# A three-attention kernel whose background work is ordered by a planner: chains forced by their own unit's need, queries ahead of projections, context transposes later

## The chip, the core and the metric

The kernel runs on one core of one Trainium2 chip. The metric is the device time of one execution in microseconds (us). TensorE multiplies, VectorE and ScalarE empty its banks and do the arithmetic between, GpSimd (POOL) does small and slow elementwise work, and SyncE (SP) issues every DMA of this kernel.

## What is computed

Two blocks follow each other on 2048 rows of width 256, with 16 heads of 16 columns and softmax in full precision. Cut to what matters:

```python
# block 0: the rows in two halves x0, x1 of 1024, with shift, scale and gate from two context rows
x0 = x0 + g * mha(mod(ln(x0)));  x1 = x1 + g * mha(mod(ln(x1)))         # each half on itself
x  = x + g * concat(attend(q(x0), k(x1), v(x1)), attend(q(x1), k(x0), v(x0))) @ proj
x  = x + g * mlp(mod(ln(x)))                                            # 256 -> 1024 -> 256, gelu
# block 1
x = layernorm(x + mha(x, x, x, mask));  x = layernorm(x + mha(x, ctx, ctx))   # ctx has 1601 rows
x = layernorm(x + relu(x @ w1 + b1) @ w2 + b2)
```

With the mask of these inputs the block-1 self-attention has effectively 512 keys; the kernel finds that on the device (four counts and a flag) and then runs its `fast_plan`.

## The kernel before

The rows are four chunks of 512. An attention **unit** is one chunk of queries with four heads (`hg`, a quarter of the 16) over all the keys that the chunk sees. Units are numbered 0 to 63 in the order of time:

| units | attention | chunks | key tiles of 128 | steps |
|---|---|---|---|---|
| 0 to 15 | block 0, own half | 0, 1, 2, 3 | 8 | 16 |
| 16 to 31 | block 0, other half | 2, 3, 0, 1 | 8 | 16 |
| 32 to 43 and 48 to 51 | block 1, self | 2, 3, 0, then 1 | 4 | 8 |
| 44 to 47 and 52 to 63 | block 1, context | 2, then 3, 0, 1 | 13 | 26 |

A **step** is one key tile for one pair of head pairs: four score matmuls (line 1266), two exponentials on ScalarE (line 1480), and every second step four matmuls with the values (line 1312). "Step 18.07" is step 7 of unit 18. While a unit is worked off, the score maxima of the next one are found for its softmax: matmuls at line 1287 into one of three PSUM banks (`take_m`), a reduction on VectorE (line 1549), and at the end `fin_a` and `fin_b`, which turn the maxima into 16 rows and send them by DMA into the query tile (`QS<-mr`). The maxima of a unit begin about nine steps ahead of it, at step .07 of the 16-step units and at .01 of the 8-step ones, and they read the queries in `QS`.

Everything else is **background**: chains of small pieces, one piece at most a step, each with a least number of steps since the piece before it. The pieces are: `stats` and `xnorm` (VectorE), `xt` (transposes, line 1360, from the tile `xn` or from `x`), `qk` (a projection half, line 1371; two of them make queries or keys), `v` (a pair of value tiles, line 1383; two per chunk), `split` and `split_end` (four GpSimd operations that write a projection as three bf16 parts), `split_out` and `split_in` (one DMA to a scratch in DRAM and six back into `QS` or `KS`), `ctx_load` (a chunk of the context into `xn`), `hid` (line 1407) and `mout` (line 1418) of an MLP (eight and two a chunk), and `out` (the output projection of a chunk, line 1395, after `norm_b`, `norm_in` and `norm_c`, which divide the heads' outputs by their sums on VectorE, by DMA and on GpSimd, line 1821). All background banks come from the same three as those of the maxima. SP issues its DMAs in the order of the plan, and waits in that order.

The planner (`attention`, `bg_step`, `bg_until`) writes that order down; nothing is chosen on the chip. A chain goes to `urgent` or to `lazy`, `lazy` with the number of the unit at which it is due. At the first unit of a chunk, before the maxima of that unit begin, `bg_until` is called with the unit's number. It runs pieces with no regard to their distances while anything is left in `urgent`, anything in `lazy` is due, or a chain has been begun at all (`cur`). The unit's own queries must be written by then.

```python
def bg_until(k):
    while urgent or any(d <= k for d, _ in lazy) or (cur and k >= 0):
        bg_step(True)
```

## Time and profile before

| | |
|---|---|
| median of three runs | 2401.0 us (2389.87 to 2401.66) |
| the profiled execution | 2393.27 us, its span 2391.5 us |
| busy: TensorE, VectorE, ScalarE, GpSimd | 86%, 66%, 53%, 20% of the span |
| mean granted clock of TensorE | 0.907 of full |
| first exponential of unit 0 | 129.8 us |

Busy shares are means over stages with different limits, so the rows below go by stretches of units. A stretch begins with its first unit's first exponential, found by counting the exponentials in their order (two a step). The granted clock is 1.00 at 2.4 GHz and 0.50 at 1.2 GHz; a value between is a mean over time at both.

### The profile page before, as it was taken

To read this page: it belongs to the slowest core of one execution; us is meant where nothing else is said; L and a number is where in the kernel's file an instruction comes from. 1 tells how busy PE (TensorE), PEld (TensorE's weight loads), DVE (VectorE), ACT (ScalarE), POOL (GpSimd) and SP (SyncE) were. 2 spreads that over 40 slices of the span, in tenths; PEclk is the share of its full clock that TensorE was granted. 3 is DMA by queue.
4 is the path that set the end of the run, shared out by engine and by line. 5 is a ranking of instruction groups with operands and counts; after the bars stand their busy time and mean duration, and the time that the engine had idled before them with its cause. 6 is when DMAs were issued, how large, how long until landed. Compare 5 with 4: busy or idle time off the path is not lost.

```text
span 2391.5 us, 33818 instructions
## 1 busy us (share of the span) xinstructions
PE 2054.4 (86%) x12890; PEld 801.9 (34%) x12890; DVE 1569.2 (66%) x2867; ACT 1265.0 (53%) x2390; POOL 472.5 (20%) x464
## 2 busy tenths in 40 slices
PE   4699979897898999879995957999799999999975
PEld 2423222232232353433532422232234334434424
DVE  3478969685676839547472526887666996796703
ACT  1036656464444647535772725368524785585560
POOL 0013323334122121213021223020303102101100
PEclk7669989898788999999997979699979999999988
DMA  7615222533026020234115232011201102000000
GB/s 147 121 49 107 70 60 70 112 93 80 6 67 114 28 43 25 56 67 87 30 31 105 57 89 62 8 43 19 64 6 39 33 6 57 12 6 13 12 15 11
DMA packets 97306, 126.66 MB, mean 53 GB/s; under 512 B 25294, under 2 KB 81983, under 8 KB 92015
## 3 DMA queue, kind: packets, MB, share of 16 engines
q1 hardware_dynamic: 97134, 124.42, 22.8%
q8 instruction: 103, 1.69, 0.3%
q14 instruction: 69, 0.56, 0.1%
HBM read 89.95 MB, written 24.74 MB: 48 GB/s over the span
## 4 chain that ended last, share of the span: by engine, by line
PE 65%; DVE 12%; DMA 6%; ACT 6%; issue 4%; SPq 3%; POOL 3%; POOLq 0%; ACTq 0%; DVEq 0%
PE ps L1312 18%; PE ps L1266 16%; PE ps L1287 13%; DVE mx L1549 6%; PE ps L1418 5%; PE ps L1371 4%; PE ps L1407 3%; SPq L1078 3%; ACT PT L1480 3%; PE ps L1395 2%; PE ps L1383 2%; DMA QS<-scr 2%; DMA scr<-S 1%; PE ps L1360 1%; ACT big L1522 1%
## 5 line engine op out<-in xcount | busy, mean ns | idle before, releaser
L1480 ACT ACTIVATE PT<-ps 128x512 f32<-128x512 f32 (+1 forms) x2112 | 1098.2, 603 | 707.5 <-PE ps L1266 702.0
L1549 DVE TENSOR_REDUCE mx<-ps 128x1 f32<-128x512 f32 x2048 | 1282.6, 683 | 285.5 <-PE ps L1287 282.7
L1287 PE MATMUL ps<-KS,QS 49*128 49x512 bf16 x2048 | 549.8, 410 | 172.1 <-DVE mx L1549 84.9
L1266 PE MATMUL ps<-QS,KS 51*128 51x512 bf16 (+3 forms) x4224 | 623.0, 392 | 8.1 <-DMA QS<-mr 7.5
L1312 PE MATMUL ps<-PT,Vt 128*32 128x512 f32 (+1 forms) x4224 | 591.7, 632 | 0.0
L1287 PEld LDWEIGHTS ps<-KS,QS 49*128 49x128 bf16 x2048 | 149.7, 95 | 782.7 <-DVE mx L1549 527.3
L1266 PEld LDWEIGHTS ps<-QS,KS 51*128 51x128 bf16 (+3 forms) x4224 | 212.2, 97 | 272.8 <-ACT PT L1480 87.4
L1788 POOL CAST nm<-nm 128x16 bf16<-128x16 f32 x64 | 12.6, 197 | 782.9 <-DVE nm L1562 782.7
L1312 PEld LDWEIGHTS ps<-PT,Vt 128*32 128x32 f32 (+1 forms) x4224 | 85.0, 109 | 151.5 <-issue 147.7
L1407 PE MATMUL ps<-XT,big 128*128 128x256 f32 x512 | 123.1, 392 | 1.9 <-ACT big L1522 1.0
L1418 PE MATMUL ps<-big 128*128 128x256 f32 x512 | 114.6, 382 | 7.8 <-ACT big L1522 5.5
L1371 PE MATMUL ps<-XT,wA 128*128 128x512 f32 (+1 forms) x216 | 110.5, 641 | 7.3 <-ACT XT L1494 2.4
L1407 PEld LDWEIGHTS ps<-XT,big 128*128 128x128 f32 x512 | 96.4, 194 | 35.7 <-ACT big L1522 12.4
L1418 PEld LDWEIGHTS ps<-big 128*128 128x128 f32 x512 | 96.0, 190 | 28.6 <-ACT big L1522 7.5
L1806 POOL CAST S<-xn 128x1024 bf16<-128x1024 f32 (+1 forms) x25 | 25.2, 1007 | 355.8 <-issue 257.9
L1485 ACT COPY Oe<-ps 128x512 f32<-128x512 f32 x64 | 38.4, 601 | 95.4 <-PE ps L1312 95.3
L1649 DVE TENSOR_TENSOR xn<-ps,G 128x512 f32<-128x512 f32 x24 | 16.5, 691 | 108.5 <-PE ps L1418 90.4
L1395 PE MATMUL ps<-wP,OD 128*128 128x256 f32 x256 | 63.7, 405 | 20.2 <-DVE OD L1638 13.9
L1522 ACT ACTIVATE big<-ps,colb 128x256 f32<-128x256 f32 x96 | 39.3, 472 | 76.2 <-PE ps L1407 76.0
L1360 PE MATMUL ps<-identF,xn 128*128 128x128 f32 (+1 forms) x162 | 30.2, 343 | 52.6 <-DMA xn<-in_ctx 38.9
L1653 DVE TENSOR_TENSOR x<-ps,x 128x512 f32<-128x512 f32 x24 | 16.6, 692 | 84.7 <-PE ps L1418 54.1
L1830 POOL TENSOR_TENSOR x<-x,xn 128x512 f32<-128x512 f32 x24 | 30.5, 1269 | 175.7 <-DVE xn L1649 175.7
...
## 6 DMA issues: line engine op xcount, KB each, us to landing
scr<-S SPq DMA_DIRECT2D x28, 768.0 KB, 3.6
...
ON<-Oe SPq DMA_DIRECT2D x256, 32.0 KB
...
```

Source lines behind the costliest of these rows:

```text
L1078: eng.dma_start(dst, src, allow_slow_non_contiguous=True).then_inc(S[name], 16)
L1266: z = eng.matmul(ps[0:w, it.bank[j], :], KS[lo:hi, part, pr, col:col + w], QS[lo:hi, part, u.qs, pr, :], start=part == 0, stop=part == 1 a ...
L1287: return eng.matmul(mbank(it)[:, 0:w], QS[lo:lo + MR, 0, u.qs, pr, 128 * it.tq:128 * it.tq + 128], KS[lo:lo + MR, 0, pr, it.lo:it.hi], sta ...
L1312: z = eng.matmul(ps[32 * j:32 * j + 32, 7, :], Vt[0:w, vt, lo:lo + 32], PT[0:w, it.pt * 4 + j, :], start=it.i == 0, stop=it.i == len(u.kts ...
L1360: z = eng.transpose(mbank(it)[:, 128 * t:128 * t + w], src[0:w, t, 128 * it.a:128 * it.a + 128], identF[0:w, 0:w])
L1371: z = eng.matmul(mbank(it)[:, 0:it.cols], wA[:, a, lo:lo + 128], XT[it.buf][:, a, 0:it.cols], start=a == 0, stop=a == 1)
L1395: z = eng.matmul(mbank(it)[:, 256 * t:256 * t + 256], OD[:, a, lo:lo + 128], wP[:, a, :], start=a == 0, stop=a == 1)
L1407: z = eng.matmul(mbank(it)[:, 256 * i:256 * i + 256], w1[:, a, lo:lo + 128], XT[0][:, a, 256 * it.hf:256 * it.hf + 256], start=a == 0, sto ...
L1418: z = eng.matmul(mbank(it)[:, 256 * t:256 * t + 256], HT[:, hc, 128 * t:128 * t + 128], w2[:, hc, :], start=hc == 0, stop=hc == 7)
L1480: eng.activation(PT[0:w, it.pt * 4 + 2 * it.pp + j, :], ps[0:w, it.bank[j], :], ACT.Exp, scale=0.25).then_inc(S["exp_done"], 1)
L1522: z = eng.activation(HT[:, hc, :], mbank(it)[:, 256 * i:256 * i + 256], ACT.Relu if it.relu else ACT.Gelu_apprx_tanh, bias=colb[:, it.bc + ...
L1549: eng.tensor_reduce(out=mx[:, u.b, c, it.i:it.i + 1], in_=mbank(it)[:, 0:it.hi - it.lo], axis=AX.X, op=ALU.max).then_inc(S["max_done"], 1)
```

## The change

Every chain now has a due unit. `bg_until(k)` forces only chains that are due by `k`, and a chain already begun only if it is due itself (`due`). A chunk's query chain stands ahead of the output projection of the chunk just finished, and when a chunk ends, a projection still pending from the chunk before is forced out (`at["out"]`) before the new chunk's division (`norm`) is queued. The distance between a context load and its transposes is eight steps for four. Some due numbers in the first phase fall from 99 to 16.

```diff
         def norm(ob):
             hold = {}
+            while at["out"]:
+                bg_step(True)
+            at["out"] = 1
...
         def do_out(c, gate, gbi):
+            at["out"] = 0
...
                     if urgent:
-                        cur.extend(urgent.pop(0)[1])
+                        due[0], chain = urgent.pop(0)
                     elif lazy:
-                        cur.extend(lazy.pop(min(range(len(lazy)), key=lambda i: (lazy[i][0], i)))[1])
+                        due[0], chain = lazy.pop(min(range(len(lazy)), key=lambda i: (lazy[i][0], i)))
                     else:
                         return
+                    cur.extend(chain)
...
         def bg_until(k):
-            while urgent or any(d <= k for d, _ in lazy) or (cur and k >= 0):
+
+            while any(d <= k for d, _ in urgent + lazy) or (cur and due[0] <= k):
                 bg_step(True)
...
-            return ([(0, load), (0, lambda: need_kv("ca")), (4, lambda: do_xt("ctx", 4, 0, cols))]
+            return ([(0, load), (0, lambda: need_kv("ca")), (8, lambda: do_xt("ctx", 4, 0, cols))]
...
             if c == 0:
-                return [out_l0(0, 0), q_l0(2, 0, 0)], []
+                return [(8, q_l0(2, 0, 0)), (9, out_l0(0, 0))], []
...
                 if c == 2:
-                    return [out_l0(2, 1) + [(0, lambda: gate_bias(2, I["L0_xattn_mlp_fc2_b"]))], q_l0(0, 0, 1)], [
+                    return [(24, q_l0(0, 0, 1)), (25, out_l0(2, 1) + [(0, lambda: gate_bias(2, I["L0_xattn_mlp_fc2_b"]))])], [
                         (28, mlp0(2))]
...
                 o = out_l1(c, "ca")
-                return [x_q(3, 1, "ca"), o] if c == 2 else [x_q(1, 1, "ca"), o] if c == 3 else [o], [(99, mlp1(c))]
+                q = {2: [(52, x_q(3, 1, "ca"))], 3: [(60, x_q(1, 1, "ca"))]}.get(c, [])
+                return q + [(99, o)], [(99, mlp1(c))]
```

No arithmetic changes, and no instruction's size. The line numbers of the engines' code are three higher in the changed kernel. Where the pieces go, by step:

| pieces | before | after |
|---|---|---|
| queries for unit 8: split_in | 6.03 | 5.00 |
| keys and values of chunks 0 and 1, block 0, other half | 10.04 to 11.03 | 9.09 to 10.10 |
| keys and values of chunk 2 | all at 18.07 | 18.07 to 18.11 |
| queries for unit 24, MLP of chunk 2 | to 22.03, to 22.07 (nine pieces at 22.07) | to 21.00, 21.09 to 22.04 |
| MLP of chunk 3 | to 26.07 (nine at 26.07) | 25.09 to 26.04 |
| first context chunk: load, transposes | 27.04, 27.08 | 27.02, 27.10 |
| context chunk 1: load, transposes | 33.05, 34.01 (whole chain there) | 33.05, 34.05 |
| context chunk 2: load, transposes | 34.01, 34.05 | 35.02, 36.02 |
| queries for unit 40 and output of chunk 2 | all at 38.01 | 37.03 to 37.07, split_in at 38.01 |
| MLP of chunk 1, with the loads of the next MLP weights | 36.02 to 37.05 | 39.06 to 41.01 |
| queries for unit 44 | projections 40.06, 40.07; split_in 41.07 | projections 41.07, 42.00; split_in 42.01 |
| output of chunk 3, block 1 self | 41.04 | 42.02 |

**Place one**, GpSimd at steps 4.01 to 5.00; `rs` is a layernorm's scale, `nm` the maxima, `big` the mask count, `S` and `xn` the split, `OD` the division, `x` the residual. Before, and then after:

```order
L1788 CAST nm<-nm 128x16
L1790 TENSOR_TENSOR nm<-nm 128x16
L1859 TENSOR_SCALAR big<-big 128x512
L1862 TENSOR_TENSOR big<-big 128x512
L1821 TENSOR_TENSOR OD<-ON,OD 128x1024
L1859 TENSOR_SCALAR big<-big 128x512
L1862 TENSOR_TENSOR big<-big 128x512
L1830 TENSOR_TENSOR x<-x,xn 128x512
L1833 TENSOR_TENSOR x<-x,GBt 128x512
L1830 TENSOR_TENSOR x<-x,xn 128x512
L1833 TENSOR_TENSOR x<-x,GBt 128x512
```

```order
L1791 CAST nm<-nm 128x16
L1793 TENSOR_TENSOR nm<-nm 128x16
L1862 TENSOR_SCALAR big<-big 128x512
L1865 TENSOR_TENSOR big<-big 128x512
L1809 CAST S<-xn 128x2x512
L1811 TENSOR_TENSOR xn<-xn,S 128x1024
L1816 CAST S<-xn 128x2x512
L1818 TENSOR_TENSOR S<-xn,S 128x2x512
L1824 TENSOR_TENSOR OD<-ON,OD 128x1024
L1862 TENSOR_SCALAR big<-big 128x512
L1865 TENSOR_TENSOR big<-big 128x512
L1833 TENSOR_TENSOR x<-x,xn 128x512
```

The four operations of the query split now stand ahead of the division by which the output projection waits.

**Place two**, TensorE at the end of step 18.05 to step 18.08; `KS,QS` are maxima, `QS,KS` scores, `PT,Vt` values, `identF,xn` transposes, `XT,wA` and `wA,XT` the projections of keys and values. Before, and then after:

```order
L1287 MATMUL ps<-KS,QS 128x512 x2
L1312 MATMUL ps<-PT,Vt 32x512 x4
L1266 MATMUL ps<-QS,KS 128x512 x8
L1360 MATMUL ps<-identF,xn 128x128 x8
L1371 MATMUL ps<-XT,wA 128x512 x4
L1383 MATMUL ps<-wA,XT 128x256 x8
L1287 MATMUL ps<-KS,QS 128x512 x4
L1312 MATMUL ps<-PT,Vt 32x512 x4
L1287 MATMUL ps<-KS,QS 128x512 x2
L1266 MATMUL ps<-QS,KS 128x512 x4
L1343 MATMUL ps<-identB,nm 32x128
L1266 MATMUL ps<-QS,KS 128x512 x4
```

```order
L1290 MATMUL ps<-KS,QS 128x512 x2
L1315 MATMUL ps<-PT,Vt 32x512 x4
L1269 MATMUL ps<-QS,KS 128x512 x8
L1290 MATMUL ps<-KS,QS 128x512 x4
L1315 MATMUL ps<-PT,Vt 32x512 x4
L1363 MATMUL ps<-identF,xn 128x128 x8
L1290 MATMUL ps<-KS,QS 128x512 x2
L1269 MATMUL ps<-QS,KS 128x512 x4
L1346 MATMUL ps<-identB,nm 32x128
L1374 MATMUL ps<-XT,wA 128x512 x2
L1269 MATMUL ps<-QS,KS 128x512 x4
L1290 MATMUL ps<-KS,QS 128x512 x2
```

Transposes, keys and values of chunk 2 stood ahead of the first maxima of unit 20 (the four at L1287), and stand behind them, a piece at a time.

**Place three**, SP's DMAs from unit 40's to unit 42's rows; `ON<-Oe` and `dd<-Oe` are a unit's outputs, `wA` the query weights of the context attention, `big` the MLP weights, `scr` the scratch of the split. Before, and then after:

```order
L1078 DMA dd<-Oe 32x1x64
L1078 DMA wA<-in_L_xattn_ca_qw 128x2x256
L1078 DMA QS<-mr 2x8x128 x2
L1078 DMA scr_r<-dd 128x64
L1078 DMA OD<-scr_r 128x1x512 x2
L1078 DMA ON<-Oe 16x512 x4
L1078 DMA dd<-Oe 32x1x64
L1078 DMA QS<-mr 2x8x128 x2
L1078 DMA scr<-S 128x6x512
L1078 DMA QS<-scr 16x4096
```

```order
L1081 DMA ON<-Oe 16x512 x4
L1081 DMA dd<-Oe 32x1x64
L1081 DMA GBt<-in_L_xattn_b 128x256
L1081 DMA G<-in_L_xattn_g 128x256
L1081 DMA G<-in_L_xattn_be 128x256
L1081 DMA big<-in_L_xattn_w 128x2x1024
L1081 DMA big<-in_L_xattn_w 128x8x256
L1081 DMA QS<-mr 2x8x128 x2
L1081 DMA wA<-in_L_xattn_ca_qw 128x2x256
L1081 DMA scr<-S 128x6x512
L1081 DMA QS<-scr 16x4096
L1081 DMA QS<-scr 32x4096
```

The weights of the next MLP (two loads of 1 MB) now stand right ahead of the maxima rows of unit 42 and of the weights of unit 44's queries.

## Rows read from the trace of the kernel before

**Rows 1.** Windows: one unit with no background work: units 7, 23 and 39.

```profile
core 0: us, PE busy (x) PEld busy (x) DVE busy (x) ACT busy (x) POOL busy (x), PEclk, DMA share, GB/s
355.70:378.10 22.40, 21.60 (x165) 6.32 (x162) 21.26 (x37) 16.92 (x34) 5.65 (x6) 1.00 0.17 55
906.40:927.80 21.40, 20.80 (x165) 6.58 (x162) 20.25 (x35) 16.91 (x34) 0.41 (x2) 1.00 0.03 8
1439.40:1450.90 11.50, 10.90 (x84) 3.29 (x82) 10.28 (x18) 8.90 (x18) 0.47 (x3) 1.00 0.05 13
```

**Rows 2.** Timeline of TensorE: pieces (start, us, instructions, idle before and its releaser).

```profile
733.64 1.09 PE L1360 MATMUL ps<-identF,xn 128*128 128x128 f32 x8
...
1240.45 1.98 PE L1371 MATMUL ps<-XT,wA 128*128 128x512 f32 x4
...
1249.84 3.72 PE L1395 MATMUL ps<-wP,OD 128*128 128x256 f32 x16
...
869.54 7.14 PE L1418 MATMUL ps<-big 128*128 128x256 f32 x32 [1.59 <-ACT big L1522]
```

**Rows 3.** Windows: units 4 to 6, and unit 6 alone.

```profile
257.90:355.70 97.80, 79.23 (x519) 24.25 (x516) 71.25 (x125) 53.26 (x103) 32.13 (x29) 0.88 0.25 67
316.40:355.70 39.30, 25.35 (x165) 6.68 (x162) 21.95 (x37) 16.99 (x34) 9.53 (x9) 0.74 0.40 91
```

**Rows 4.** Timeline of TensorE: the wait in unit 6.

```profile
337.94 1.01 PE L1287 MATMUL ps<-KS,QS 49*128 49x512 bf16 x3 [12.80 <-issue]
```

**Rows 5.** Timeline of GpSimd: first operation of the split, and the division.

```profile
311.10 1.04 POOL L1806 CAST S<-xn 128x1024 bf16<-128x1024 f32 x1 [13.45 <-issue]
...
315.54 2.14 POOL L1815 TENSOR_TENSOR S<-xn,S 128x1024 bf16<-128x1024 f32 x1
...
394.09 2.35 POOL L1821 TENSOR_TENSOR OD<-ON,OD 128x1024 f32<-128x1024 f32 x1 [4.79 <-DMA OD<-scr_r]
```

**Rows 6.** Windows: units 8 to 11, unit 17, units 18 and 19.

```profile
378.10:515.20 137.10, 123.36 (x744) 41.84 (x741) 103.58 (x195) 75.00 (x141) 53.39 (x47) 0.91 0.40 96
686.10:722.90 36.80, 34.01 (x205) 11.98 (x202) 26.52 (x53) 20.04 (x38) 14.22 (x14) 1.00 0.37 114
722.90:790.60 67.70, 55.96 (x358) 19.00 (x355) 45.54 (x86) 36.02 (x69) 13.15 (x13) 0.87 0.51 89
```

**Rows 7.** Timeline of TensorE: unit 18, first maxima of unit 20, first scores of unit 19.

```profile
745.47 0.39 PE L1287 MATMUL ps<-KS,QS 49*128 49x512 bf16 x2 [0.16 <-DMA QS<-scr]
...
766.50 1.89 PE L1266 MATMUL ps<-QS,KS 51*128 51x512 bf16 x8 [7.48 <-DMA QS<-mr]
```

**Rows 8.** Windows: units 20 to 23, 24 to 31, and 29 to 30.

```profile
790.60:927.80 137.20, 127.79 (x816) 55.97 (x813) 90.74 (x167) 83.42 (x158) 24.21 (x26) 0.96 0.14 32
927.80:1226.40 298.60, 268.09 (x1681) 118.04 (x1677) 174.16 (x317) 179.76 (x327) 59.10 (x62) 0.98 0.25 53
1126.10:1207.40 81.30, 75.77 (x467) 38.42 (x469) 41.42 (x76) 57.86 (x96) 15.59 (x17) 1.00 0.18 40
```

**Rows 9.** Timeline of TensorE: the waits for the context, units 27 and 34.

```profile
1074.03 1.94 PE L1360 MATMUL ps<-identF,xn 128*128 128x128 f32 x8 [13.38 <-DMA xn<-in_ctx]
...
1270.02 1.94 PE L1360 MATMUL ps<-identF,xn 128*128 128x128 f32 x8 [11.13 <-DMA xn<-in_ctx]
```

**Rows 10.** Windows: units 34 and 35, unit 38, units 42 and 43.

```profile
1258.40:1332.70 74.30, 45.15 (x230) 18.99 (x228) 27.83 (x57) 20.36 (x39) 14.80 (x15) 0.79 0.46 95
1388.60:1439.40 50.80, 24.94 (x116) 10.38 (x114) 16.32 (x34) 10.09 (x19) 15.06 (x12) 0.70 0.40 104
1482.80:1546.70 63.90, 49.87 (x222) 11.79 (x219) 44.30 (x84) 17.79 (x34) 6.77 (x8) 0.60 0.17 30
```

**Rows 11.** Timeline of TensorE: output projection in unit 38, first maxima of unit 44.

```profile
1400.66 6.35 PE L1395 MATMUL ps<-wP,OD 128*128 128x256 f32 x16 [5.77 <-DMA wP<-in_L_xattn_sa_ow]
...
1494.27 0.41 PE L1335 MATMUL ps<-KS,QS 49*128 49x65 bf16 x8 [11.00 <-issue]
```

**Rows 12.** The page's DMA issues (KB, us to landing), and SP's timeline in unit 42.

```profile
scr<-S SPq DMA_DIRECT2D x28, 768.0 KB, 3.6
...
1482.43 2.65 SPq L1078 DMA_DIRECT2D QS<-scr  x6
```

36 lines of the change are left out of this document (16 added, 20 removed).

## The prediction

> **What bounds the kernel now.** I read first the windows of units that carry no background work [rows 1]. In unit 7 TensorE is busy 21.6 of 22.4 us and VectorE 21.3; in unit 23 it is 20.8 and 20.3 of 21.4; in the short unit 39 it is 10.9 and 10.3 of 11.5. Both engines are full, so a bare unit has no hole in which a background piece could lie: a piece's TensorE time is paid wherever it stands, forced or spread. What a new order can change is only what comes on top: waits of TensorE, and the stretches of half clock behind them.
>
> So I price each stretch as its time, less its bare units, less its pieces, and call the rest the leftover. The pieces come from the timeline [rows 2]: transposes 1.09, a projection half 1.98 (a pair of value tiles is the same count of work, and I take the same), an output projection 3.72, a quarter of an MLP 7.14. A query chain is then 5.1, keys with values 9.0, an MLP 29.7. The pieces' numbers do not change, so only leftovers are compared. The profiled execution took 2393.3, 0.3% under the median of 2401.0; the sum is made against 2393.3.
>
> **What a chain leaves over where nothing is late.** Unit 17 carries keys, values and queries (13.0): 36.8 - 21.4 - 13.0 = 2.4 [rows 6]. Units 4 to 6 leave 97.8 - 67.2 - 8.8 = 21.8; less unit 6's wait and its half clock (below, 16.9) that is 4.9 for one query chain and one output projection [rows 3, 4]. I take 3.5 a chain, between 2.4 and 4.9.
>
> **Units 4 to 6, gain 17.** TensorE waits 12.8 us in unit 6 for the queries of unit 8 [rows 4], whose DMAs are issued at step 6.03 while the maxima want them at 6.07. The unit is 39.3 - 22.4 = 16.9 over bare, so the half clock behind the wait (mean 0.74) costs 4.1 [rows 1, 3]. After the change the DMAs stand at 5.00, 23 steps ahead of 6.07 at 1.4 us each, over 30 us: the wait cannot remain. What is late next: place one of the order has the split ahead of the division, 311.1 to 317.7 on GpSimd and then 2.35 [rows 5], 9.0 from a piece placed at 4.08, with the projection at 5.00, eight steps or 11.2 us later. That is hidden by 1 to 2 us; I book 1 for it, and up to 5 at the low end. Leftover after: 3.5 + 1 = 4.5 against 21.8.
>
> At this place a page of the Trainium skill, "TensorE: Matmul & The Clock Gate" (terms), prices throttled time at itself times one less the granted share. The mean of 0.74 over 39.3 us makes about 20 us of half clock, so by the page the clock cost would be 10 and not 4.1; the row is lower, since TensorE stood still for 12.8 of that time. By the page the gain here would be about 23 and the predicted total 6 less.
>
> **Units 8 to 11, gain 9.** Leftover before: 137.1 - 89.6 - 26.8 = 20.7 (queries, output, two times keys and values) [rows 1, 6]. The chain that was forced at 10.07 because it had been begun is spread; three chains leave 10.5, and 1 for the division: 11.5.
>
> **Units 18 and 19, a loss of 6.5.** Place two. Before, keys and values of chunk 2 were run at 18.07, from 733.6, and the queries of unit 20 had landed when they were done at 745.5: only 0.16 of waiting [rows 2, 7]. The wait had been filled. Now the maxima stand first, so TensorE waits from about 733.6 to 745.5, 11.8 us, with the 4.1 of clock behind it, and the chain follows in the half clock, where transposes take 1.94 for 1.09 [rows 2, 9]; I take 3 for that, a third of its 9.0. With 3.5 for the chain that is 22.4. Gone is the 7.48 wait at 766.5 for the maxima rows of unit 19, whose DMAs stood in SP's queue behind the keys' [rows 7]. Leftover before: 67.7 - 42.8 - 9.0 = 15.9 [rows 6].
>
> **Units 20 to 23, gain 2.7.** Leftover before: 137.2 - 85.6 - 38.5 = 13.1 [rows 8]. An MLP with an output, spread as it will be, stands in units 29 and 30: 81.3 - 42.8 - 33.4 = 5.1, and more in truth since unit 30 prepares a short unit; I take 7. With a query chain 10.5. Nine forced pieces at 22.07 did not leave much over, so spreading them cannot give much.
>
> **Units 24 to 31, gain 2.4.** The first context transposes wait 13.4 us [rows 9]. They move four steps of 1.34 (21.4 over 16) away from a load that stands two steps earlier and still behind the same DMAs; I count the distance alone, 5.4, and 1 of clock: 6.4. The rest of the stretch (298.6 in all [rows 8]) keeps its leftover but for the MLP of chunk 3 and the keys behind it, which were forced and are spread: 4 more, from 7 for a spread MLP with its output and 3.5 for a chain against what unit 22's like left.
>
> **Units 34 to 43, gain 13.5.** Three terms.
> Units 34 and 35: 74.3 - 23.0 - 18.0 = 33.3 [rows 10], of which TensorE stands still 29.2 (74.3 less 45.15). The first wait is 11.1 [rows 9]; four steps at 1.44 (11.5 over 8) take 5.7 of it, 5.4 stay with 2 of clock, the second is covered by eight steps, and two chains leave 2.4 each: 12.2. Gain 21.
> Unit 38: 50.8 - 11.5 - 8.8 = 30.5, TensorE still 25.9 [rows 10]. The queries of unit 40 still land late, as split_in stays at 38.01. But the second half of the split no longer waits behind a residual that waited 5.8 for weights [rows 11] (7 with the operation itself), and three steps (4) stand between. 25.9 - 11 = 15, with 4 of clock 19. Gain 11.5.
> Units 42 and 43: place three. VectorE is busy 44.3 of 63.9 [rows 10], unit 42 holding the maxima of a long unit. TensorE waits 11.0 [rows 11] for queries whose second projection stood at 40.07. Now it stands at 42.00, one step ahead of the maxima. From it to landing: the copy 0.8, the split 6.6, the scratch 3.6, the six loads from 1482.4 to 1494.3, 11.8 [rows 5, 11, 12]: 22.8, less a step, 21. That is 10 more. The output projection and its layernorm fall into the stretch in which VectorE is full: 4. The query weights stand behind 2 MB of MLP weights; the like cost 5.8 at the output projection [rows 11]: 5. Loss 19.
>
> Sum: 17.3 + 9.2 - 6.5 + 2.7 + 2.4 + 13.5 = 38.6, and 2393.3 - 38.6 = 2354.7. Since the profiled execution lay a little under the median, I name 2357. Units 50 and 51 shift by some steps; a few hidden MLP pieces leave a stretch in which VectorE is full, 0 to 2, booked at nothing. Head, units 12 to 17 and the tail after 52 are the same instructions in the same order.
>
> **Bounds of the unknown costs.** A spread chain: 2.4 to 4.9, on nine chains +10 or -12. The division at four places: 0 to 5 each, -16. Unit 42: from no more than the 10 to 30 in all, +9 or -11. The clock: the page's half, +6 to +15. So gains from about 5 to 65.
>
> **The rivals.**
> Forecast, 0.60: the waits for queries and context go, a third of it comes back in units 18 and 42; 2357.
> More comes back in the queues, 0.17: the division is late at units 5, 9, 21 and 25 by up to 5, unit 42 costs 30, and a split_in that waits on SP holds the next unit's maxima rows as it did at 766.5 [rows 7]. For it: both engines' queues are in order and the query chain is now put ahead on both. Against: 23 steps of room. 2393 less 10 to 20: 2378. The skill's page "DMA: Bandwidth & Descriptors" (anatomy of one DMA) says that any semaphore wait happens on the issuing sequencer before dispatch, which is that queueing; the 7.48 us agree.
> Chains cost nothing where they are free, and the clock stays up, 0.13: leftovers at unit 17's 2.4 and context waits gone: 2330.
> Slower, 0.06: the three banks. A forced chain ran its pieces one behind another; spread, each takes a bank from the maxima, and VectorE's next reduction waits for ScalarE to empty it. 33 pieces were forced (2 in unit 10, 4, 9, 9, 5 and 4 in 18, 22, 26, 34, 38). If each spread piece costs 1.2 us more than I take, the gain is nil, and from 1.6 the kernel is slower beyond the bound: about 2410 at 1.7. Against: unit 17's seven pieces left 2.4 in all. A page of the Trainium skill, "TensorE: Matmul & The Clock Gate" (a second HAM failure mode), says that micro-idle time between groups that cycle through PSUM banks makes the clock fall back and rise; the trace disagrees where pieces are spread, in units 29 and 30, at 1.00 [rows 8].
> No change, 0.04: gain and loss cancel, 2393.
>
> **How the numbers follow.** What a measurement of this kernel can tell from no change is about 0.5%, 12 us. Faster takes the forecast, the free chains, and nearly two thirds of the queue case: 0.84. Same: 0.10. Slower: 0.06. The range 2327 to 2388 leaves out the slow case, the cancelled one and the ends of the outer two; the forecast's own is 2338 to 2376.
>
> **What the profile after would show.** Unit 6 at 22 to 25 us with no wait for QS. At 18.07 a wait of about 12 for QS<-scr that was 0.16, and none for QS<-mr at unit 19. Context waits of about 7 in unit 27 and 5 in unit 34, none for chunk 2. Unit 38 still waiting for queries, 10 to 15. Unit 42's wait near 21. The forecast is wrong if output projections wait on GpSimd, if unit 42 waits over 30, or if the units with a spread MLP (21 and 22, 25 and 26) leave over more than 10 a pair.

## The result, and the profile after

The changed kernel takes 2385.0 us (median of 11 runs, 2380.4 to 2391.8), the kernel before 2394.7 on the same chip (median of 11, 2387.8 to 2402.4): a ratio of 0.9958, 95% interval 0.9941 to 0.9975. It is 10 us faster, not the 39 that the prediction's sum gave, and 28 above the 2357 that it named. The profiled executions took 2393.3 before and 2381.9 after, 11.4 apart.

Windows of the changed kernel, cut as those of before (the second column is the length of the stretch, then the busy time of each engine, the granted clock and the DMA share). In order: units 4 to 6, unit 6, units 8 to 11, 18 and 19, 20 to 23, 24 to 31, 34 to 38, 39 to 43, and 50 to 52:

```profile
core 0: us, PE busy (x) PEld busy (x) DVE busy (x) ACT busy (x) POOL busy (x), PEclk, DMA share, GB/s
255.30:335.40 80.10, 73.73 (x519) 23.49 (x516) 70.75 (x125) 53.16 (x103) 32.27 (x29) 1.00 0.30 82
313.00:335.40 22.40, 21.62 (x165) 6.32 (x162) 21.25 (x37) 16.92 (x34) 5.65 (x6) 1.00 0.17 55
357.80:485.70 127.90, 115.35 (x744) 39.29 (x741) 104.34 (x195) 74.51 (x142) 53.75 (x47) 0.99 0.45 105
689.20:759.20 70.00, 53.89 (x358) 18.59 (x355) 45.49 (x86) 36.14 (x69) 13.14 (x13) 0.88 0.49 86
759.20:899.60 140.40, 127.96 (x816) 54.81 (x813) 91.15 (x167) 93.89 (x165) 24.23 (x26) 0.96 0.14 32
899.60:1204.10 304.50, 276.92 (x1681) 119.73 (x1677) 174.33 (x317) 190.40 (x335) 59.08 (x62) 0.95 0.24 52
1236.10:1364.80 128.70, 88.46 (x505) 31.87 (x503) 63.09 (x119) 48.38 (x91) 29.66 (x30) 0.84 0.47 92
1364.80:1529.70 164.90, 125.03 (x633) 51.21 (x630) 82.78 (x157) 69.11 (x118) 27.84 (x28) 0.78 0.15 40
1705.10:1851.70 146.60, 127.85 (x666) 52.58 (x664) 92.69 (x182) 50.77 (x98) 32.47 (x27) 0.81 0.17 38
```

Three stretches of the kernel before that were not shown above, units 34 to 38, 39 to 43 and 50 to 52:

```profile
1258.40:1439.40 181.00, 122.95 (x640) 59.48 (x638) 67.91 (x133) 71.70 (x121) 38.06 (x36) 0.83 0.37 80
1439.40:1546.70 107.30, 90.87 (x497) 25.97 (x494) 78.61 (x143) 45.81 (x87) 19.10 (x21) 0.76 0.16 37
...
1722.50:1864.80 142.30, 120.78 (x667) 51.17 (x664) 92.61 (x182) 50.83 (x99) 31.98 (x27) 0.88 0.19 41
```

Against [rows 3, 6, 8] this gives the account of the two executions:

| stretch | before | after | gain | gain forecast |
|---|---|---|---|---|
| units 4 to 6 | 97.8 | 80.1 | 17.7 | 17.3 |
| units 8 to 11 | 137.1 | 127.9 | 9.2 | 9.2 |
| units 18 and 19 | 67.7 | 70.0 | -2.3 | -6.5 |
| units 20 to 23 | 137.2 | 140.4 | -3.2 | 2.7 |
| units 24 to 31 | 298.6 | 304.5 | -5.9 | 2.4 |
| units 34 to 43 | 288.3 | 293.6 | -5.3 | 13.5 |
| units 50 to 52 | 142.3 | 146.6 | -4.3 | 0 |
| all else | | | 5.5 | 0 |

The last line is scatter: the instructions there are the same in the same order. It is 11.4 less the sum of the others. The head (129.8 us to the first exponential before, 126.2 after) and units 12 to 17 (207.7 and 203.5) gain 7.8, and the rest gives 2.3 back. The lines above it carry scatter too, which the experiments below show where they repeat a plan. The plan of before took 67.7, 67.7 and 63.8 in units 18 and 19 in three kernels, and 288.3, 291.3 and 293.5 in units 34 to 43. That of the changed kernel took 127.9 to 130.1 in units 8 to 11.

TensorE's waits of over 2.4 us between units 18 and 43 after. (Outside, units 14, 15, 50 and 63 have waits of over 5 us too, as long as before within 0.5.) In order: first maxima of unit 20; first maxima behind the statistics in unit 21; context transposes in unit 27; scores of unit 29; maxima rows' transposes in unit 29; first maxima of unit 36; output projection and first maxima of unit 40; second query projection of unit 44, and its first maxima. In brackets stands the idle time before the row, and what ended it:

```profile
712.21 1.01 PE L1290 MATMUL ps<-KS,QS 49*128 49x512 bf16 x3 [13.83 <-DMA QS<-scr]
...
806.47 0.61 PE L1290 MATMUL ps<-KS,QS 49*128 49x512 bf16 x1 [5.50 <-DVE mx L1552]
...
1044.56 1.94 PE L1363 MATMUL ps<-identF,xn 128*128 128x128 f32 x8 [7.20 <-DMA xn<-in_ctx]
...
1091.76 1.04 PE L1269 MATMUL ps<-QS,KS 51*128 51x512 bf16 x4 [3.14 <-DMA QS<-mr]
...
1118.80 0.27 PE L1346 MATMUL ps<-identB,nm 128*32 128x128 bf16 x1 [2.42 <-POOL nm L1793]
...
1256.60 1.01 PE L1290 MATMUL ps<-KS,QS 49*128 49x512 bf16 x3 [20.02 <-DMA QS<-scr]
...
1335.69 6.12 PE L1398 MATMUL ps<-wP,OD 128*128 128x256 f32 x16 [8.42 <-DMA wP<-in_L_xattn_sa_ow]
1349.43 1.01 PE L1290 MATMUL ps<-KS,QS 49*128 49x512 bf16 x3 [6.64 <-DMA QS<-scr]
...
1442.29 3.75 PE L1374 MATMUL ps<-XT,wA 128*128 128x512 f32 x4 [6.91 <-DMA wA<-in_L_xattn_ca_qw]
1471.66 0.41 PE L1338 MATMUL ps<-KS,QS 49*128 49x65 bf16 x8 [22.42 <-issue]
```

The 12.80 of unit 6 [rows 4] is gone, and so is the wait for the second context chunk [rows 9]. Unit 27 waits 7.20 where it waited 13.38. The wait of 22.42 is that forecast for unit 42 (21). The longest of the others, 20.02 in unit 34, no step of the prediction had, nor the 8.42 in unit 37.

What holds TensorE at 806 shows on GpSimd: the product of gate and bias of the MLP (L1854) waits 5.68 for its load, and the inverse deviations (L1797, L1800) stand behind it in the same queue:

```profile
801.70 1.26 POOL L1854 TENSOR_TENSOR GBt<-GBt,G 128x512 f32<-128x512 f32 x1 [5.68 <-DMA GBt<-in_L_xattn_mlp_fc_b]
803.05 0.23 POOL L1797 TENSOR_SCALAR rs<-mv 128x4 f32<-128x4 f32 x1
803.36 1.04 POOL L1800 TENSOR_TENSOR rs<-rs,mh 128x4 f32<-128x4 f32 x1
```

VectorE waits for them 3.69 us with the reductions of maxima behind:

```profile
804.43 1.38 DVE L1586 TENSOR_SCALAR xn<-x,mv,rs 128x256 f32<-128x256 f32 x4 [3.69 <-POOL rs L1800]
805.73 0.68 DVE L1552 TENSOR_REDUCE mx<-ps 128x1 f32<-128x512 f32 x1
```

And the stretch that follows runs at half clock (windows ahead of, and in, that stretch):

```profile
788.20:804.70 16.50, 12.23 (x81) 5.29 (x81) 10.53 (x24) 8.93 (x17) 7.80 (x9) 1.00 0.72 130
804.70:814.90 10.20, 8.43 (x36) 2.34 (x37) 6.20 (x13) 2.17 (x5) 0.22 (x1) 0.50 0.01 2
```

The sequence is: a load not landed, GpSimd held, then VectorE, then TensorE, then the clock. SP issued this load at 791.9, and GpSimd was free for the product at 796.0. Before, the load was issued at 803.6, and the product came only at 819.8, with no wait:

```profile
819.79 1.27 POOL L1851 TENSOR_TENSOR GBt<-GBt,G 128x512 f32<-128x512 f32 x1
```

The query chain's statistics stood behind it there, and those of the MLP came at 850.0.

### The profile page after: what moved, and what is told of

Its sections match the earlier page's. It is cut to its first block, busy times and chain, and to the rows that moved or that the text cites. A ratio compares the mean times of both kernels' runs of the same rounds, so it can differ in the third digit from the quotient of the medians.

```text
span 2380.0 us, 33831 instructions
## 1 busy us (share of the span) xinstructions
PE 2047.6 (86%) x12890; PEld 795.7 (33%) x12890; DVE 1568.6 (66%) x2867; ACT 1285.6 (54%) x2406; POOL 473.2 (20%) x464
## 4 chain that ended last, share of the span: by engine, by line
PE 63%; DVE 13%; ACT 7%; DMA 6%; issue 5%; SPq 3%; POOL 3%; POOLq 0%; ACTq 0%; DVEq 0%
PE ps L1315 18%; PE ps L1269 15%; PE ps L1290 12%; DVE mx L1552 7%; PE ps L1421 5%; PE ps L1374 4%; PE ps L1410 3%; SPq L1081 3%; ACT PT L1483 3%; DMA QS<-scr 2%; PE ps L1386 2%; PE ps L1398 2%; DMA scr<-S 2%; DVE st L1575 1%; ACT big L1525 1%
## 5 line engine op out<-in xcount | busy, mean ns | idle before, releaser
L1374 PE MATMUL ps<-XT,wA 128*128 128x512 f32 (+1 forms) x216 | 109.0, 631 | 10.6 <-DMA wA<-in_L_xattn_ca_qw 7.4
L1410 PEld LDWEIGHTS ps<-XT,big 128*128 128x128 f32 x512 | 96.4, 195 | 41.9 <-ACT big L1525 17.3
L1797 POOL TENSOR_SCALAR rs<-mv 128x4 f32<-128x4 f32 x29 | 6.6, 227 | 316.8 <-DVE mv L1580 316.7
L1398 PEld LDWEIGHTS ps<-wP,OD 128*128 128x128 f32 x256 | 51.8, 208 | 37.8 <-issue 24.0
```

What stands on the lines that cost most here:

```text
L1374: z = eng.matmul(mbank(it)[:, 0:it.cols], wA[:, a, lo:lo + 128], XT[it.buf][:, a, 0:it.cols], start=a == 0, stop=a == 1)
L1398: z = eng.matmul(mbank(it)[:, 256 * t:256 * t + 256], OD[:, a, lo:lo + 128], wP[:, a, :], start=a == 0, stop=a == 1)
L1410: z = eng.matmul(mbank(it)[:, 256 * i:256 * i + 256], w1[:, a, lo:lo + 128], XT[0][:, a, 256 * it.hf:256 * it.hf + 256], start=a == 0, sto ...
```

## The experiments

Fourteen kernels. Times are medians; each ratio is to the kernel before on the same chip. They ran on five chips, so their ratios compare them better than their times. Where a stretch is given, it is from the profiled execution.

**The rule alone.** In the changed kernel, outputs stand ahead of queries again (shown for chunk 0; likewise for the others in block 0) and the context transposes at 4 steps:

```diff
-                return [(8, q_l0(2, 0, 0)), (9, out_l0(0, 0))], []
+                return [(9, out_l0(0, 0)), (8, q_l0(2, 0, 0))], []
...
-            return ([(0, load), (0, lambda: need_kv("ca")), (8, lambda: do_xt("ctx", 4, 0, cols))]
+            return ([(0, load), (0, lambda: need_kv("ca")), (4, lambda: do_xt("ctx", 4, 0, cols))]
```

> The due times alone: each chain forced only by its own unit, but output projections still ahead of queries and context transposes still 4 steps behind their load. Theory A (a forced chain had filled a wait, so the rule by itself only uncovers waits; the gains came from the new order of queries): units 4 to 6 stay near the 97.8 us of before and units 8 to 11 within 5 of 137; unit 18 as in the changed kernel, 70 for units 18 and 19; the whole within 6 us of before, 2389 to 2401. Theory B (forcing itself was the cost, and spreading is the gain): units 20 to 23 and 34 to 43 fall by 3 or more each, the whole at 2385 or less. If neither, and units 34 to 43 carry the 5 us loss alone, the rule is the loss: over 2400.

2422.7 us, ratio 1.0114 (1.0093 to 1.0136): the rule by itself is a loss of over 1%. Units 4 to 6 stay at 96.9; units 18 and 19, 20 to 23 and 50 to 52 are dearer than before by 4, 6 and 8:

```profile
723.30:795.00 71.70, 55.74 (x356) 19.10 (x354) 45.41 (x86) 36.13 (x69) 13.14 (x13) 0.86 0.48 84
795.00:938.50 143.50, 129.80 (x816) 55.56 (x813) 90.92 (x167) 94.22 (x165) 24.21 (x26) 0.95 0.13 31
...
1738.20:1888.20 150.00, 131.58 (x667) 52.71 (x664) 92.72 (x182) 50.79 (x99) 31.86 (x27) 0.78 0.17 37
```

Theory B is out: in the old order, spreading gains nothing in these stretches. Theory A has the direction, but the loss is over 20 us larger than its band allows. Units 34 to 43 take 288.4, as before, so the third reading, that they carry the loss, is out too. They show what the forced chain had covered: with nothing forced, TensorE waits 20.04 in unit 34 for the queries of unit 36, a wait that the kernel before does not have.

```profile
1294.48 1.01 PE L1290 MATMUL ps<-KS,QS 49*128 49x512 bf16 x3 [20.04 <-DMA QS<-scr]
```

**The order alone.** The same due numbers and queries ahead, but every urgent chain forced as before, and 4 steps:

```diff
-            while any(d <= k for d, _ in urgent + lazy) or (cur and due[0] <= k):
+            while urgent or any(d <= k for d, _ in lazy) or (cur and k >= 0):
```

> The new order alone: queries ahead of output projections, but all urgent chains still forced at each chunk and context transposes 4 steps behind their load. Theory A: units 4 to 6 fall to 80 and units 8 to 11 by about 6 to 9, unit 18 keeps the 67.7 of before with units 18 and 19, units 34 to 43 stay at 288 since their chains are forced as before; units 20 to 31 show what the order costs in the queues. If the loss there (3.2 and 5.9 in the changed kernel) is the order's, the whole is 2394.7 - 27 + 9 = 2377; if it is the rule's, 2368. Theory B (forcing is the cost): the gain at units 4 to 11 is there but the rest is as before, 2368 too, and then the 9 us come from the rule.

2387.7 us, ratio 0.9961 (0.9947 to 0.9974): all that the whole change gains. Units 4 to 6 take 80.1; units 8 to 11 stay at 137.1, and the rule alone left them at 138.3, so their 9.2 need both. With the order alone TensorE waits 7.15 in unit 10 for the maxima rows, with the rule alone 3.44 for queries; the changed kernel has neither wait. Order alone, then rule alone:

```profile
474.67 1.89 PE L1269 MATMUL ps<-QS,KS 51*128 51x512 bf16 x8 [7.15 <-DMA QS<-mr]
...
458.41 1.01 PE L1290 MATMUL ps<-KS,QS 49*128 49x512 bf16 x3 [3.44 <-DMA QS<-scr]
```

Units 24 to 31 take 306.3 and 34 to 43 293.5. The whole is over 10 above what either theory gave (2377 and 2368): units 20 to 31 take 9 more than before and units 34 to 43 take 5 more, of which up to 5 each can be scatter.

**The distance.** The changed kernel with the context transposes at 4 steps:

```diff
-            return ([(0, load), (0, lambda: need_kv("ca")), (8, lambda: do_xt("ctx", 4, 0, cols))]
+            return ([(0, load), (0, lambda: need_kv("ca")), (4, lambda: do_xt("ctx", 4, 0, cols))]
```

> The changed kernel with the context transposes back at 4 steps behind their load. This brings the query chain of unit 32 from step 28.15 back to 28.07, and the MLP of chunk 1 back to units 37 and 38, half of it forced. Theory A (the distance cost more than it gave, through what it pushed back): unit 27 waits 12 to 13 again instead of 7, 5 us more; units 28 to 31 lose their queue waits, 4 to 6 us less; units 34 to 43 go from 293.5 to about 285, unit 42 falling from 68 to near 55 with no MLP ahead of its queries; in all 5 to 9 us below the changed kernel, near 2377. Theory B (the distance is the part that gains): unit 27 up 6 and unit 34 up by 10 without a return elsewhere, 2395 or more.

2386.0 us, ratio 0.9958 (0.9944 to 0.9972): no difference from the changed kernel. Unit 27 takes 47.5 instead of 40.4, as both theories had it; units 28 to 30 take 119.7 instead of 121.2, so A's queue waits there hardly fell; units 34 to 43 take 288.9 instead of 293.5. Seven lost and six returned: the distance is neither the gain nor the loss, and the whole lies between the two theories (2377 and 2395).

**The first part alone.** From unit 16 on the forcing rule, output order and distance of before:

```diff
+            while any(d <= k for d, _ in urgent + lazy) or (cur and due[0] <= k) or (at["all"] and (urgent or cur)):
...
         def fast():
+            at["all"] = True
```

> Only the first part (units 0 to 15) takes the new order and the due times; from unit 16 on the chains are forced as before, outputs ahead, context transposes at 4 steps. Theory A (all of the gain stands at units 4 to 11, and the sum of what follows is a loss of 15 to 20): 17.7 + 9.3 = 27 below before, about 2368, and 17 below the changed kernel. Theory B (the gain of units 4 to 11 is given back later whatever the later order, or the later stretches cost by chance): 2380 or more, with units 18 to 52 again some 10 above before.

2372.9 us, ratio 0.9893 (0.9849 to 0.9937), 12 below the changed kernel (16 by the ratios). Theory A: units 0 to 15 hold the gain, and what follows costs some of it back. Units 16 to 52, here, in the changed kernel, and before:

```profile
619.40:1844.30 1224.90, 1065.09 (x6486) 420.46 (x6483) 767.82 (x1410) 653.41 (x1215) 249.22 (x242) 0.91 0.23 52
```

```profile
613.80:1851.70 1237.90, 1070.21 (x6485) 417.93 (x6483) 766.88 (x1410) 673.70 (x1230) 249.65 (x242) 0.90 0.23 51
```

```profile
645.50:1864.80 1219.30, 1058.87 (x6486) 419.04 (x6483) 767.31 (x1410) 652.63 (x1215) 248.87 (x242) 0.91 0.23 52
```

The first and the last of these have the same instructions in the same order and differ by 5.6. The later part of the change costs 13 to 19 us.

**The gate times bias** moved from the output projection of chunk 2 to the end of the key chain before it.

```diff
-            urgent.extend([(20, out_l0(3, 0) + [(0, crs_start)]), (20, kv_l0(3, 1, 1)), (24, kv_l0(2, 1))])
+            urgent.extend([(20, out_l0(3, 0) + [(0, crs_start)]), (20, kv_l0(3, 1, 1)), (24, kv_l0(2, 1) + [(0, lambda: gate_bias(2, I["L0_xattn_mlp_fc2_b"]))])])
...
-                    return [(24, q_l0(0, 0, 1)), (25, out_l0(2, 1) + [(0, lambda: gate_bias(2, I["L0_xattn_mlp_fc2_b"]))])], [
+                    return [(24, q_l0(0, 0, 1)), (25, out_l0(2, 1))], [
```

> The changed kernel with one item moved: the gate times bias of the MLP, with its load, from behind the output projection of chunk 2 (step 21.00) to the end of the key chain before (18.11). Theory A (GpSimd, held 5.7 us for that load, blocks the statistics behind it, and through VectorE the maxima): the 5.5 us wait of TensorE at 806 and the half clock behind it go, unit 21 falls from 52.0 to 44 to 46, the whole by 5 to 8. Theory B (VectorE is full there whatever GpSimd does, and the wait only shows it): unit 21 stays within 2 of 52 and the whole does not change.

2378.1 us, ratio 0.9931 (0.9911 to 0.9951), 7 below the changed kernel. Unit 21 falls from 52.0 to 46.2 and TensorE's wait from 5.50 to 1.89:

```profile
793.30:839.50 46.20, 42.61 (x250) 21.48 (x250) 25.27 (x50) 29.70 (x49) 6.74 (x8) 0.96 0.24 42
```

Theory A. The loss in units 20 to 23 is this one load: they take 134.6, and before they took 137.2. The size is less sure than one pair makes it: unit 21 took 50.0 to 52.0 in the six kernels with the changed plan there, and 45.1 to 48.6 in the six with this load moved, 4 less on average.

**The queries of unit 36** four steps earlier:

```diff
-        def x_q(c, slot, p):
-            return [(0, lambda: need_q(p)), (4, lambda: do_xt("x", c))] + q_steps(c, slot, 8 if p == "sa" else 12)
+        def x_q(c, slot, p, gap=4):
+            return [(0, lambda: need_q(p)), (gap, lambda: do_xt("x", c))] + q_steps(c, slot, 8 if p == "sa" else 12)
...
-                return [(36, x_q(3, 1, "sa")), (37, out_l0(1, 1) + [(0, l1_out_start)])], [
+                return [(36, x_q(3, 1, "sa", 0)), (37, out_l0(1, 1) + [(0, l1_out_start)])], [
```

> The changed kernel with the query chain of unit 36 begun four steps earlier (transposes at 32.01, loads issued at 33.03, ahead of the loads of biases and context in SP's queue instead of behind them at 33.07). Theory A (the 20.0 us wait of TensorE in unit 34 is for these queries, held in SP's queue behind the output chain's loads): the wait falls to 8 to 12 and unit 34 from 38.5 to 27 to 31, the whole 8 to 11 less. Theory B (the wait is set by the landing of the loads themselves or by the free slot, not by their place): unit 34 stays above 35.

2378.1 us, ratio 0.9911 (0.9880 to 0.9941). The wait falls from 20.02 to 7.54, a little under A's 8, and unit 34 from 38.5 to 28.1:

```profile
1244.17 1.01 PE L1290 MATMUL ps<-KS,QS 49*128 49x512 bf16 x3 [7.54 <-DMA QS<-scr]
```

**The MLP of chunk 1** behind the queries of unit 44, in units 43 and 44 instead of 39 to 41:

```diff
-                    (48, mlp0(1) + [(0, l1_mlp_start)])]
...
-                    return [(44, x_q(2, 1, "ca")), (45, o)], []
+                    return [(44, x_q(2, 1, "ca")), (45, o)], [(48, mlp0(1) + [(0, l1_mlp_start)])]
```

> The changed kernel with the MLP of chunk 1 not begun before the queries of unit 44 are out: it runs in units 43 and 44 (steps 43.05 to 44.06) instead of 39 to 41. Theory A (the 28 us lost in units 39 to 43 are the late queries and the full VectorE, since the MLP pushed the query chain from 40.05 to 41.06): units 39 to 47 fall from 307.8 to between 280 and 290, the wait for the queries of unit 44 from 22.4 to 11 or less and the weight wait of 6.9 at 41.07 goes. Theory B (the MLP costs that much wherever it is placed here): units 39 to 47 within 8 of 307.8, the loss now in units 43 to 45.

2378.7 us, ratio 0.9915 (0.9879 to 0.9951). Units 39 to 47 fall by 11.7, to 296.1, half of what A expected. The wait for the queries is 11.71 instead of 22.42, near what A had, and that for the weights is gone. But where the MLP now stands, units 43 and 44 take 100.0, which is 43 more than the 56.6 without it, for pieces of 29.7. So neither theory has it:

```profile
1365.60:1661.70 296.10, 265.40 (x1698) 94.95 (x1694) 195.07 (x354) 179.59 (x331) 46.94 (x49) 0.88 0.14 35
1461.20:1561.20 100.00, 87.89 (x522) 42.62 (x520) 52.64 (x99) 59.98 (x100) 16.67 (x15) 0.91 0.12 37
```

**The layernorm of chunk 2** forced at 50.01, as before:

```diff
-                return q + [(99, o)], [(99, mlp1(c))]
+                return q + [(52 if c == 2 else 99, o)], [(99, mlp1(c))]
```

> The changed kernel with the layernorm behind the output projection of chunk 2 forced at 50.01 as before, so that the MLP behind it ends at 51.07 again and not at 52.01. Theory A (the last MLP piece and the query chain, two steps later, fall into the steps in which VectorE is full): unit 52 from 59.5 to 50.6, unit 50 back from 51.4 to 55.8, in all 4.3 less. Theory B (clock phase): unit 52 stays at 58 to 60 and the whole is unchanged.

2381.3 us, ratio 0.9927 (0.9896 to 0.9959). Unit 52 falls to 50.6 as A has it, but unit 50 takes 59.0 instead of 51.4, and the stretch 145.4 instead of 146.6. In the two experiments above with before's order here ("order alone" and "first part alone") it took 145.1 and 145.2, where the kernel before took 142.3. So the 4.3 of the table is mostly scatter, and what is left of it, about 1, can't be told.

**All five places mended** (b1): the last four edits, and the keys of chunk 2 due at unit 20, so that they are forced at 18.07 again, with the gate's product behind them.

```diff
-... (24, kv_l0(2, 1) + [(0, lambda: gate_bias(2, I["L0_xattn_mlp_fc2_b"]))])])
+... (20, kv_l0(2, 1) + [(0, lambda: gate_bias(2, I["L0_xattn_mlp_fc2_b"]))])])
```

> The changed kernel with five places mended: keys of chunk 2 forced at 18.07 again (they fill the wait for the queries of unit 20), the gate times bias of the MLP behind them, the queries of unit 36 four steps earlier, the MLP of chunk 1 behind the queries of unit 44, the layernorm of chunk 2 forced at 50.01. If the losses are separate waits, each at its place, they add up: units 18 and 19 at 64 to 68, units 20 to 23 at 135, unit 34 at 28, units 39 to 47 at 296, units 50 to 52 at 145; together 31 to 35 below the changed kernel, 2348 to 2354. If mending one only moves the wait to the next (one engine is full throughout), less than half of it, 2365 or more.

2358.3 us, ratio 0.9843 (0.9822 to 0.9864), 27 below the changed kernel where the sum of the parts was 31 to 35. Four add up: unit 34 takes 25.7, units 39 to 47 299.9 (4 more than expected), units 20 to 23 133.8, and 50 to 52 145.6. The fifth, in units 18 and 19, gained nothing (69.6 against 70.0): the 13.83 wait for queries is filled and down to 1.79, but the wait for the maxima rows of unit 19 is back, at 8.55:

```profile
715.95 0.59 PE L1289 MATMUL ps<-KS,QS 49*128 49x512 bf16 x3 [1.79 <-DMA QS<-scr]
...
737.90 1.46 PE L1268 MATMUL ps<-QS,KS 51*128 51x512 bf16 x6 [8.55 <-DMA QS<-mr]
```

**The same, with unit 40's queries and output weights earlier** (b2).

```diff
-                    return [(40, x_q(0, 0, "sa")), (41, o)], []
+                    return [(40, [(0, lambda: need_o("sa"))] + x_q(0, 0, "sa", 0)), (41, o)], []
```

> As b1, and the query chain of unit 40 begun four steps earlier, with the load of the output weights ahead of it (36.07 instead of 37.06). If TensorE's waits in units 37 and 38 (8.4 for the output weights at 37.07, 6.6 for the queries) are set by the place of those DMAs, both shrink by the 4 steps of 1.44 or more and units 34 to 38 fall by 8 to 12 against b1, the whole to 2340 to 2345. If the weights are late since the 16 DMA engines are full of context and other loads, the wait at 37.07 stays at 6 or more and the gain is under 4.

2356.7 us, ratio 0.9844 (0.9825 to 0.9863): the same. The wait for weights (8.43) is gone, but the queries now land behind them, and the maxima rows too:

```profile
1324.81 1.89 PE L1268 MATMUL ps<-QS,KS 51*128 51x512 bf16 x8 [6.52 <-DMA QS<-mr]
1338.27 1.01 PE L1289 MATMUL ps<-KS,QS 49*128 49x512 bf16 x3 [11.58 <-DMA QS<-scr]
```

The sum of TensorE's two waits rose from 15.6 (8.43 and 7.18) to 18.1. Neither theory had that.

**The short context chain out of unit 28**, on top of b1 (b3).

```diff
-                        (32, mlp0(3)), (32, sa_kv(now())), (44, ctx_kv(0, 512, 4, now())), (44, ctx_kv(3, 512, 4, now()))]
+                        (32, mlp0(3)), (32, sa_kv(now())), (44, ctx_kv(0, 512, 4, now()))]
...
-                    return [(32, x_q(2, 0, "sa")), (33, out_l0(0, 1))], [(36, mlp0(0))]
+                    return [(32, x_q(2, 0, "sa")), (33, out_l0(0, 1))], [(36, mlp0(0)), (44, ctx_kv(3, 512, 4, now()))]
```

> As b1, and the short context chain (65 columns) taken out of unit 28 to 30.05 to 31.07, behind the MLP of chunk 0, so that the queries of unit 32 go from 28.15 to 28.05 and their DMAs from 29.09 to 28.15. Theory A (the loss of 8.9 us in units 28 to 30 is queueing: the maxima rows of unit 29 stand behind a load in SP's queue that waits, and the split behind the division holds the residual): units 28 to 31 fall from 141.6 in b1 to 131 to 135, with no wait for QS<-mr at unit 29, the whole 6 to 10 less than b1. Theory B (the MLP spread over 29 and 30 costs that by itself): 139 or more, the whole as b1 within 3.

2351.9 us, ratio 0.9803 (0.9782 to 0.9825). Units 28 to 31 fall by 4.9, from 141.6 to 136.7, between the theories; the wait for the maxima rows of unit 29 is gone, and one of 2.20 for the query weights is new.

**The MLP in unit 45**, on top of b3 (b4).

```diff
-                    return [(44, x_q(2, 1, "ca")), (45, o)], [(48, mlp0(1) + [(0, l1_mlp_start)])]
+                    return [(44, x_q(2, 1, "ca")), (45, o)], []
...
-                    return [(49, o)], [(48, x_q(1, 0, "sa"))]
+                    return [(49, o)], [(48, mlp0(1) + [(0, l1_mlp_start)]), (48, x_q(1, 0, "sa"))]
```

> As b3, and the MLP of chunk 1 later still: in unit 45 (45.07 to 45.16) instead of 43.05 to 44.06. In b1 it cost 44 us in units 43 and 44 where its pieces are 29.7. Theory A (it cost more there since VectorE is full with the maxima of a long unit and the half clock of unit 42 reaches over): units 43 to 47 fall from 204.0 to 188 to 192. Theory B (in a long unit an MLP costs 44 wherever it stands, since VectorE is full in all of them): they stay above 200.

2355.7 us, ratio 0.9824 (0.9809 to 0.9840), no gain over b3. Units 43 to 47 take 205.9: B's number, but not its reason. VectorE is busy 37.6 of unit 45's 83.3, and TensorE waits 6.22 for query weights:

```profile
1497.90:1581.20 83.30, 74.12 (x427) 37.16 (x425) 37.62 (x71) 52.22 (x85) 10.18 (x11) 0.94 0.11 36
```

```profile
1570.16 3.75 PE L1373 MATMUL ps<-XT,wA 128*128 128x512 f32 x4 [6.22 <-DMA wA<-in_L_xattn_sa_qw]
```

At each of the three places of this MLP something small was late behind it, and there its last step issues 2 MB of weights for the next one. The last two kernels move only those loads.

**The MLP weights later, in the changed kernel:**

```diff
             def l1_mlp_start():
                 plain_bias((0, 0), I["L1_xattn_b2"])
                 load_lnp(2)
+
+            def l1_mlp_load():
                 load_mlp(I["L1_xattn_w1"], I["L1_xattn_w2"])
...
-                    return [(44, x_q(2, 1, "ca")), (45, o)], []
+                    return [(44, x_q(2, 1, "ca")), (45, o + [(0, l1_mlp_load)])], []
```

> The changed kernel with only the 2 MB of layer 1's MLP weights loaded later, behind the output projection of chunk 3 (step 43.00 instead of 41.01), so that the query weights of unit 44 no longer stand behind them. Theory A (these loads are the 6.9 us wait for the query weights at 41.07): the wait goes, unit 41 falls from 28.7 to about 21, the queries land earlier, and units 39 to 43 fall from 164.9 to between 150 and 157. Theory B (the query weights are late because of their own place, at 41.02, two steps behind the last MLP piece): the wait stays over 5 and the stretch within 2 of 165.

2374.4 us, ratio 0.9913 (0.9883 to 0.9943), 11 below the changed kernel for two loads moved. The wait of 6.91 is gone, unit 41 takes 20.9, units 39 to 43 156.1; the wait for the queries in unit 42 stays at 22.39:

```profile
1420.90:1441.80 20.90, 19.59 (x114) 10.13 (x111) 9.63 (x17) 9.96 (x21) 2.96 (x4) 1.00 0.16 39
```

```profile
1466.26 0.41 PE L1340 MATMUL ps<-KS,QS 49*128 49x65 bf16 x8 [22.39 <-issue]
```

**The same on top of b3** (b5; the loads stand behind the queries of unit 48).

```diff
-                    return [(49, o)], [(48, x_q(1, 0, "sa"))]
+                    return [(49, o)], [(48, x_q(1, 0, "sa") + [(12, l1_mlp_load)])]
```

> As b3, with the same 2 MB loaded at 45.15 instead of 44.06, behind the queries of unit 48. In b1 the MLP of chunk 1 took 47 us of units 43 and 44 for pieces of 29.7, and TensorE waited 6.7 at 1526 for the division, which waits for a DMA. Theory A (the division's DMA stood behind the 2 MB): that wait goes and unit 44 falls from 74.5 to 66 to 69, the whole 5 to 9 less than b3. Theory B (the rest of the cost is the half clock behind unit 42 and the pieces themselves): unit 44 stays above 72.

2344.0 us (2341.6 to 2347.4, 5 runs), ratio 0.9790 (0.9765 to 0.9814): the fastest of all, 52 below before and 41 below the changed kernel. Unit 44 falls from 74.5 to 66.1, and the wait of 6.6 for the division is gone:

```profile
1477.30:1551.80 74.50, 65.10 (x386) 32.70 (x387) 38.84 (x73) 38.68 (x69) 16.13 (x13) 0.91 0.15 47
```

```profile
1473.20:1539.30 66.10, 62.03 (x384) 31.13 (x385) 38.63 (x73) 38.65 (x67) 15.48 (x13) 0.97 0.07 21
```

## Why the prediction was wrong

**What held.** The first term is right in mechanism and size: units 4 to 6 gained 17.7 (17.3), and the order alone gives it. Units 8 to 11 gained 9.2 as forecast (7.0 to 9.2 in the kernels with the same plan), but their mechanism was only half told: the prediction gave the gain to the spreading, and the rule alone, which spreads, left them at 138.3. The division was not late at unit 5. At units 4 to 6 the Trainium skill's page "TensorE: Matmul & The Clock Gate" (terms) would have given an estimated gain of about 23. The trace does not agree: the row's 4.1 for the clock fits the 17.7. Unit 18's wait came as foreseen (13.83 for 11.8), the stretch lost 2.3 and not 6.5: beside the wait it left over 4.4, where 10.6 were booked for clock, chain and half clock. Which of these was too large is not shown, and by the scatter above the loss can be anything from 1 to 6. Unit 27 waits 7.20 (about 7). Unit 42 waits 22.42 (21).

**What failed first: units 34 and 35, "Gain 21", which was 11.** The step said that of 29.2 us in which TensorE stood still in units 34 and 35 only 5.4 would remain, since two context waits explain them. The trace of before showed only the last link: while the context chain was being forced (34.01), the queries of unit 36 were on their way too, issued at 1263.35 (step 33.07), and the first maxima that read them came only at 1281.63, when that chain was done, with no wait:

```profile
1263.35 3.01 SPq L1078 DMA_DIRECT2D QS<-scr  x6
...
1281.63 0.39 PE L1287 MATMUL ps<-KS,QS 49*128 49x512 bf16 x2
```

In the changed kernel these queries took 15.6 us from issue (1241.04) to TensorE's start (1256.60). By that (an estimate) they landed at about 1279 before: their lateness lay hidden under the chain and its wait. With the chain no longer in front, the maxima of unit 36 stood in front, and waited 20.02. The rule alone has this wait (20.04), the order alone, which forces the chain, has not. Moving these queries four steps took 12.5 of the wait and 10 of the unit. I had followed this reasoning at unit 18, where I booked it, and not here. So units 34 to 38 gained 22.6 (181.0 - 29.7 for the MLP that left, less 128.7) and not 32.5. By what each part holds (the chain of context chunk 2, 9.0, went from unit 34 to unit 36), units 34 and 35 gained 11.1 (74.3 less 54.2 and 9.0) and units 36 to 38 the other 11.5. So "Gain 11.5" for unit 38 held in size, though not in its waits: the queries' fell from 18.45 to 6.64 (10 to 15 was forecast), and 8.42 for the output weights in unit 37, where 5.77 had been in unit 38, stood ahead of them. The wait of before:

```profile
1425.45 1.01 PE L1287 MATMUL ps<-KS,QS 49*128 49x512 bf16 x3 [18.45 <-DMA QS<-scr]
```

**Then "Loss 19" for the other half, which was 27.9** (164.9 less the MLP's 29.7, against 107.3). The wait for queries was sized right; the weights "5" were 6.9 in the wait, and 8.7 with what followed (experiment with the two loads). The MLP itself was moved into these units at the bare price of its pieces, though the prediction's own figure for a spread MLP with its output leaves 7 over. With the loads moved, units 39 to 41 bear that out: 73.7 against 43.4 before, with 29.7 of MLP more and between 5 and 6 of other pieces less, which leaves about 6.

**"Units 20 to 23, gain 2.7"** was a loss of 3.2. I had priced the MLP's spreading and not that GpSimd's queue now holds the gate's product, whose load had just been issued, ahead of the statistics. Shown by moving it: 5.8 in unit 21, 4 on average over six kernels each. It also made units 21 and 22 leave over 14, more than the 10 that the prediction named as a sign of being wrong; with the load moved they leave 8.

**"Units 24 to 31 ... keeps its leftover"**, 2.4 gained in the forecast, 5.9 lost in the table. Units 24 to 27 and 28 to 30 each hold the same pieces as before. Units 24 to 27, where the two changes were booked, gained 3.1, near the 2.4. Units 28 to 30, booked at nothing, lost 8.9 (112.3 to 121.2, the granted clock 1.00 and 0.94), and this is no scatter: the plan of before gave 112.3 and 113.7 there in two executions, that of the changed kernel 120.2 to 122.6 in eight. Eight steps of distance push the query chain of unit 32 behind the short context chain (28.07 to 28.15), and output and MLP with it. Taking the short chain out of unit 28 gave 115.5 to 116.9 in three kernels. Going back to four steps alone returned only 1.5, so the rest is not shown. Units 50 to 52, booked at nothing, cost about 1, no more than the scatter.

**The rivals.** From 2394.7 the gain of 9.7 falls between "More comes back in the queues" (10 to 20 gained, 2378, 0.17) and "No change" (2393, 0.04), and below the 12 that the prediction called the least that can be told from none. Of mechanisms the first is the nearer, though not at its places: not the division, nor unit 42 beyond its forecast, but loads that stand ahead of others: the gate's bias ahead of statistics, two loads of 1 MB ahead of query weights, a division's row ahead of maxima rows (on SP, OD's load at 1086.5 and then the maxima rows of unit 29, 3.14 late). There the Trainium skill's page "DMA: Bandwidth & Descriptors" (anatomy of one DMA) was named: a semaphore wait is served on the issuing sequencer, before dispatch. The trace agrees at these rows: VectorE had written them by 1076.1, and SP, whose DMA before was issued at 1077.1, issued nothing until OD's load at 1086.5, and them at 1087.9. The rival with the three banks fell: spread pieces that were free of waits (units 8 to 11) cost no more than was taken. The forecast of 2357 was 28 too low. The largest single part of it, the 10 of units 34 and 35, is for want of a question that I asked at one place only: what was this forced chain covering?
